# Opening of the first graph layer rearranged: masks loaded apart, logit vectors from a product, slope taken behind the maximum

## The edit

- The second load of weights is cut in two: the transposed masks (h_t, 256 KB) come in a load of their own, ahead of the rest (448 KB).
- s_rep and the columns of the node and edge vectors in the projection come from one product of W transposed with the vectors on TensorE, copied out by ScalarE; VectorE formed them before.
- The count of each edge's members, and the mask MX built on it, stand ahead of the logits.
- The maximum is taken of the logits before the leaky slope; the slope follows while TensorE transposes the maximum. The reduced maximum is multiplied by -1 and by -0.2, and the smaller product is the bias.
- The aggregate takes two more-than-feature columns: the ones column and h @ a_ge, so the edge's score comes out of the same sum. The split in three bf16 parts reads PSUM directly.
- Half of the first degree products moves ahead of the transposes of the exponentials; fillers (`unread`) there and further on are fewer. The reciprocal of beta is taken before the first difference; the flag, its transpose and `valid` come earlier.

```diff
+                eng.dma_start(c["h_t"], w0[:, W0_FIRST:W0_FIRST + HALF]).then_inc(h_in, 16)
+                eng.dma_start(w0_s[:, W0_FIRST + HALF:], w0[:, W0_FIRST + HALF:]).then_inc(w0_in, 16)
...
# tensor
-                unread(18, 7)
+                unread(14, 7)
+                eng.wait_ge(w0a_in, 16)
+                nc.tensor.matmul(bank[6][:, 0:P + 4], c["w_t"], c["vectors"], start=True, stop=True)\
+                    .then_inc(k_["multiplied"], 1)
+                unread(4, 7)
...
-                unread(3, 7)
-                eng.wait_ge(ln0["ready"], 1)
-                eng.wait_ge(k_["weights"], 4)
-                nc.tensor.matmul(bank[5], s_rep[:, :], hT[:, :], start=True, stop=True).then_inc(k_["s"], 1)
-                eng.wait_ge(w0a_in, 16)
-                for tt in range(TT):
-                    mm = nc.tensor.matmul(bank[tt][:, 0:258], hT[:, columns_of(tt)], c["proj"], start=True, stop=True)
-                    if tt % 2 == 1:
-                        mm.then_inc(k_["proj"], 1)
-
-                unread(4, 7)
-                eng.wait_ge(k_["alpha_max"], 1)
-                nc.tensor.transpose(bank[5][0:1, 0:P], amax[:, :], ident[:, :]).then_inc(k_["top_p"], 1)
+                unread(1, 7)
+                eng.wait_ge(k_["weights"], 2)
                 eng.wait_ge(k_["const"], CONSTS)
                 eng.wait_ge(k_["mask_t"], 1)
                 nc.tensor.matmul(bank[6], ones2[:, :], MT[:, :], start=True, stop=True).then_inc(k_["count"], 1)
-                eng.wait_ge(k_["proj_s"], 3)
-                unread(1, 0)
-                eng.wait_ge(k_["top_row"], 1)
-                nc.tensor.matmul(bank[5][:, P:P + 1], mrow[0:1, :, :].rearrange("p a e -> p (a e)"), neg_one[0:1, :],
-                                 start=True, stop=True).then_inc(k_["top_n"], 1)
+                unread(1, 7)
+                eng.wait_ge(ln0["ready"], 1)
+                nc.tensor.matmul(bank[5], s_rep[:, :], hT[:, :], start=True, stop=True).then_inc(k_["s"], 1)
+
+                def projected(tt):
+                    return nc.tensor.matmul(bank[tt][:, 0:260], hT[:, columns_of(tt)], c["proj"], start=True, stop=True)
+                projected(0)
+                projected(1).then_inc(k_["proj"], 1)
+                projected(2)
+                eng.wait_ge(k_["alpha_max"], 1)
+                nc.tensor.transpose(bank[5][0:1, 0:P], amax[:, :], ident[:, :]).then_inc(k_["top_p"], 1)
+                projected(3).then_inc(k_["proj"], 1)
...
+                eng.wait_ge(k_["top_row"], 1)
+                nc.tensor.matmul(bank[5][:, P:P + 2], mrow[0:1, :, :].rearrange("p a e -> p (a e)"), slopes[:, :],
+                                 start=True, stop=True).then_inc(k_["top_n"], 1)
...
-                unread(5, 0)
+                eng.wait_ge(k_["proj_s"], 3)
+                unread(1, 0)
+                eng.wait_ge(k_["top_v"], 1)
+                eng.wait_ge(adj_in[0], 16)
+                degrees_of(0, 0)
                 eng.wait_ge(k_["alpha_exp"], 1)
                 for tt in range(TT):
                     mm = nc.tensor.transpose(bank[6][:, columns_of(tt)], LG[:, columns_of(tt)], ident[:, :])
...
-                                              start=j == 0, stop=j == T - 1)
+                        mm = nc.tensor.matmul(bank[0][half(d), 0:F + 2], alT[:, tt, half(par)], hW[:, j, 0:F + 2],
+                                              start=j == 0, stop=j == T - 1)
...
                 neighbours(0)
-                eng.wait_ge(k_["top_v"], 1)
-                degrees(0)
+                degrees_of(0, 1)
...
-                unread(1, 6)
...
-                eng.wait_ge(k_["scored"], 1)
-                unread(2, 6)
# scalar
+                eng.wait_ge(k_["multiplied"], 1)
+                nc.scalar.copy(s_rep[:, :], bank[6][:, 0:P]).then_inc(k_["weights"], 1)
+                nc.scalar.copy(c["proj"].rearrange("p (a f) -> p a f", a=2)[:, :, P:P + 2],
+                               bank[6][:, P:P + 4].rearrange("p (a f) -> p a f", a=2)).then_inc(k_["weights"], 1)
# vector
-                eng.wait_ge(w0a_in, 16)
-                st.did(nc.vector.tensor_tensor(w_prod[:, 0, :], c["w_dup"], c["node"], ALU.mult))
...
-                eng.wait_ge(w0_in, 16)
+                eng.wait_ge(h_in, 16)
                 nc.vector.tensor_scalar(MT[:, :], c["h_t"], 0.0, None, ALU.is_gt).then_inc(k_["mask_t"], 1)
                 eng.wait_ge(k_["mask_t"], 1)
+                eng.wait_ge(k_["count"], 1)
+                nc.vector.scalar_tensor_tensor(MX[:, :], bank[6], 0.0, MT[:, :], ALU.is_equal, ALU.max)\
+                    .then_inc(k_["mask_x"], 1)
...
                 st.did(nc.vector.tensor_tensor(LG[:, :], bank[5], NT[:, :], ALU.min))
                 st.wait()
+                nc.vector.tensor_reduce(amax[:, :], LG[:, :], X, ALU.max).then_inc(k_["alpha_max"], 1)
                 st.did(nc.vector.scalar_tensor_tensor(LG[:, :], LG[:, :], 0.2, LG[:, :], ALU.mult, ALU.max))
-                st.wait()
-                nc.vector.tensor_reduce(amax[:, :], LG[:, :], X, ALU.max).then_inc(k_["alpha_max"], 1)
...
-                nc.vector.tensor_copy(namax[:, :], bank[5][:, P:P + 1]).then_inc(k_["top_v"], 1)
+                nc.vector.tensor_reduce(namax[:, :], bank[5][:, P:P + 2], X, ALU.min).then_inc(k_["top_v"], 1)
...
-                st.did(nc.vector.reciprocal(asum[:, :], bank[0][:, F:F + 1]))
-                st.wait()
-                nc.vector.tensor_scalar(aggx[:, 0:F], bank[0][:, 0:F], asum[:, :], None, ALU.mult)\
-                    .then_inc(k_["agg_out"], 1)
-                eng.wait_ge(k_["agg_out"], 1)
-                st.did(nc.vector.tensor_scalar(geb[:, :], aggx[:, 0:F], 0.0, -1.0, ALU.max, ALU.add))
-                st.did(nc.vector.scalar_tensor_tensor(gprod[:, :], bank[0][:, 0:F], asum[:, :], c["ge"], ALU.mult,
-                                                      ALU.mult, accum_out=aggx[:, F:F + 1]))
...
-                split(slice(0, F + 1), k_["g_f"])
+                nc.vector.reciprocal(asum[:, :], bank[0][:, ONE:ONE + 1]).then_inc(k_["inverse"], 1)
+                eng.wait_ge(k_["inverse"], 1)
+                st.did(nc.vector.tensor_scalar(G[:, 0, 0:F + 1], bank[0][:, 0:F + 1], asum[:, :], None, ALU.mult))
+                st.did(nc.vector.tensor_scalar(geb[:, :], bank[0][:, 0:F], asum[:, :], 0.0, ALU.mult, ALU.max))
+                st.wait()
+                nc.vector.scalar_tensor_tensor(ar[:, 0:F + 1], bank[0][:, 0:F + 1], asum[:, :], G[:, 0, 0:F + 1],
+                                               ALU.mult, ALU.subtract).then_inc(k_["rest_f"], 1)
+                nc.vector.scalar_tensor_tensor(G[:, 1, 0:F + 1], bank[0][:, 0:F + 1], asum[:, :], G[:, 0, 0:F + 1],
+                                               ALU.mult, ALU.subtract).then_inc(k_["g_f"], 1)
+                eng.wait_ge(k_["rest_f"], 1)
+                eng.wait_ge(k_["g_f"], 1)
+                nc.vector.tensor_tensor(G[:, 2, 0:F + 1], ar[:, 0:F + 1], G[:, 1, 0:F + 1], ALU.subtract)\
+                    .then_inc(k_["g_f"], 1)
...
                 st.did(nc.vector.tensor_scalar(beta[:, :, :], ex2[:, 0, :, :], 1.0, None, ALU.add))
+                st.wait()
+                nc.vector.reciprocal(beta[:, :, :], beta[:, :, :]).then_inc(k_["beta"], 1)
                 diff(0)
-                st.wait()
-                nc.vector.reciprocal(beta[:, :, :], beta[:, :, :]).then_inc(k_["beta"], 1)
```

More of the change, by code:

```diff
@@ L46 @@
 X, XY = mybir.AxisListType.X, mybir.AxisListType.XY
-W0_COLS = dict(proj=258, w_dup=F, node=F, gn=F, ge=F, h_t=HALF, h_nat=T * E, fc=2 * P, av=P, fcb=1)
-W0_FIRST = 258 + 4 * F
+W0_COLS = dict(proj=260, w_t=P, vectors=P + 4, h_t=HALF, h_nat=T * E, fc=2 * P, av=P, fcb=1)
+W0_FIRST = 260 + P + P + 4
 W1_COLS = dict(w1a=P, w1b=P, w2=P, w2t=P, w3t=P, b1=1, b2=1, b2_row=F, iv=F, b_out=F,
@@ L308, in gnn_stack @@
         NN, sc = (sb(n, [P, T, E], scope=l0) for n in ("NN", "sc"))
-        ne, cnt, p_n, nmx, zacc = (sb(n, [P, T], scope=l0) for n in ("ne", "cnt", "p_n", "nmx", "zacc"))
+        ne, cnt, nmx, zacc = (sb(n, [P, T], scope=l0) for n in ("ne", "cnt", "nmx", "zacc"))
         valid, beta, wgt = (sb(n, [P, T, SLOTS], scope=l0) for n in ("valid", "beta", "wgt"))
@@ L316, in gnn_stack @@
         slot = sb("slot", [P, 1], scope=l0)
-        hW, hWi = sb("hW", [P, T, F + 1], scope=l0), sb("hWi", [P, T, F], scope=l0)
+        hW, hWi = sb("hW", [P, T, F + 3], scope=l0), sb("hWi", [P, T, F], scope=l0)
+        EDGE, ONE, NODE = F, F + 1, F + 2
         alT = sb("alT", [P, TT, P], scope=l0)
-        aggx, ar = sb("aggx", [P, F + 2], scope=l0), sb("ar", [P, F + 2], scope=l0)
+        ar = sb("ar", [P, F + 2], scope=l0)
         G = sb("G", [P, 3, F + 2], bf16, scope=l0)
-        geb, exg, he, gprod = (sb(n, [P, F], scope=l0) for n in ("geb", "exg", "he", "gprod"))
+        geb, exg, he = (sb(n, [P, F], scope=l0) for n in ("geb", "exg", "he"))
         heT = sb("heT", [F, P], scope=l0)
@@ L337, in gnn_stack @@
         CHUNK = 2
```

(95 more changed lines are left out.)

29 lines of the change are left out of this document (5 added, 24 removed).

## What the kernel has to compute

```python
h = x @ W
s = leaky_relu(h @ a_node, 0.2)
alpha = softmax(where(H.T > 0, s[:, None, :], NEG), axis=-1)      # B, E, N
agg = einsum('ben,bnf->bef', alpha, h)
beta = sigmoid((h @ a_gn)[:, None, :] + (agg @ a_ge)[:, :, None])
all_he = elu(beta * h + (1 - beta) * agg)                         # B, E, N, F
industry = einsum('nm,bmf->bnf', adj / max(adj.sum(-1), 1), x @ W_ind)
se = attn_scores(elu(agg))            # attn_scores(f) = tanh(f @ fcW + fcb) @ av
coefs1 = softmax(where(H > 0, se, NEG), axis=-1)
g = einsum('bne,benf->bnf', coefs1, all_he)
# out: industry and g, mixed by a softmax over their attn_scores
```

## Baseline

| | |
|---|---|
| time, median of 3 (lowest to highest) | 231.55 us (231.42 to 232.1) |
| profiled execution: its own time, span of its slowest core | 232.29 us, 230.8 us |
| spans of the eight cores | 228.6 to 230.8 us |
| mean granted clock of TensorE, profiled core (of the others) | 0.987 (0.993 to 0.998) |
| busy share of the span: PE, DVE, ACT, POOL | 92%, 72%, 50%, 14% |
| exponential of the logits on ACT (L757), start and length | 16.78 us, 0.72 us |
| first layer in the span | 0 to about 71 us |

### Its profile

How to read it: one execution, slowest core, us unless ns; L and a number is a source line. 1 busy time by engine, 2 the same in 40 slices (tenths; PEclk the granted TensorE clock), 3 DMA queues, 4 the chain that set the end, 5 groups by cost and what they waited for, 6 DMA issues and landing times.

```text
span 230.8 us, 6836 instructions; the slowest of 8 cores (228.6 to 230.8 us)
## 1 busy us (share of the span) xinstructions
PE 211.8 (92%) x2513; PEld 153.8 (67%) x2513; DVE 167.3 (72%) x431; ACT 116.4 (50%) x316; POOL 33.1 (14%) x64
## 2 busy tenths in 40 slices
PE   7969999899998999999999997899899987999891
PEld 7847656577777666667489886777555544678650
DVE  2566598887946998868986686888776678757551
ACT  2341127035436862513644589999965546564300
POOL 6050045768800400000000000000000000000000
PEclk9997999999999999999999999999999999999997
DMA  5999500000000297000000000000029900000001
GB/s 141 271 305 344 191 3 4 6 0 3 0 3 1 48 182 139 0 0 4 4 3 3 3 0 3 3 3 0 3 97 277 351 9 0 3 0 3 0 4 54
DMA packets 2198, 14.23 MB, mean 62 GB/s; under 512 B 240, under 2 KB 496, under 8 KB 880
## 3 DMA queue, kind: packets, MB, share of 16 engines
q1 hardware_dynamic: 2016, 11.64, 16.1%
q0 software_dynamic: 144, 2.10, 5.3%
HBM read 15.57 MB, written 0.26 MB: 69 GB/s over the span
## 4 chain that ended last, share of the span: by engine, by line
PE 67%; DVE 12%; issue 8%; ACT 5%; DMA 4%; POOL 1%; DVEq 1%; SPq 0%; ACTq 0%; POOLq 0%
PE ps L1120 9%; PE ps L1435 5%; PE ps L673 4%; DMA w_s<-w 4%; PE ps L1798 4%; PE ps L1846 4%; PE ps L1896 3%; PE ps L1462 3%; PE ps L1336 3%; PE ps L1835 3%; PE ps L1479 2%; ACT adjM L1577 2%; DVE picks L2012 2%; PE ps L1826 2%; PE ps L1093 2%
## 5 line engine op out<-in xcount | busy, mean ns | idle before, releaser
L1577 ACT ACTIVATE adjM<-ps,nmax 128x128 f32<-128x128 f32 x64 | 22.7, 384 | 2.1 <-DVE nmax L1662 2.1
L1120 PE MATMUL ps<-adjT,hn 128*64 128x256 f32 x192 | 21.8, 382 | 0.0
L179 PE MATMUL ps<-ones 128*128 128x128 f32 x116 | 19.6, 321 | 1.6 <-POOL ones L465 1.6
L179 PEld LDWEIGHTS ps<-ones 128*128 128x128 f32 x116 | 17.5, 229 | 4.6 <-issue 4.5
L1120 PEld LDWEIGHTS ps<-adjT,hn 128*64 128x64 f32 x192 | 13.3, 137 | 7.4 <-issue 1.0
L1577 ACT ACTIVATION_READ_ACCUMULATOR adjM<-ps,nmax 128x1 f32 x64 | 14.4, 225 | 0.0
L501 POOL TENSOR_TENSOR dd<-dd,beta 128x640 f32<-128x640 f32 x8 | 10.9, 1370 | 21.0 <-DVE beta L955 14.6
L1354 DVE SCALAR_TENSOR_TENSOR picks<-picks 128x512 f32<-128x512 f32 x16 | 10.3, 687 | 3.9 <-PE ps L1798 3.9
L1479 PE MATMUL ps<-ident,adjM 128*128 128x128 f32 x64 | 9.8, 278 | 3.4 <-DVE adjM L1670 3.3
L1346 ACT ACTIVATE picks<-ps,w_s 128x512 f32<-128x512 f32 x16 | 10.1, 684 | 5.4 <-PE ps L1336 5.4
L1662 DVE TENSOR_REDUCE nmax<-ps 128x4 f32<-128x512 f32 x16 | 10.9, 687 | 1.9 <-PE ps L1468 1.9
(11 more groups left out here) (333 smaller groups left out, 482.1 us busy)
## 6 DMA issues: line engine op xcount, KB each, us to landing
adjT<-adj_t SPq DMA_DIRECT2D x8, 1024.0 KB, 13.8
adj<-adj_n POOLq DMA_DIRECT2D x1, 2048.0 KB, 17.4
w_s<-w SPq DMA_DIRECT2D x1, 1701.0 KB, 23.2
w_s<-w SPq DMA_DIRECT2D x1, 704.5 KB, 8.9
w_s<-w SPq DMA_DIRECT2D x1, 257.0 KB, 3.1
xs<-x SPq DMA_DIRECT2D x1, 256.0 KB, 2.9
out<-adj SPq DMA_DIRECT2D x2, 128.0 KB, 2.2
```

The lines of the kernel that those rows point to most:

```text
L179: nc.tensor.matmul(bank[b][:, 0:P], ones[:, :], ones[:, :], start=True, stop=True)
L1120: mm = nc.tensor.matmul(hid_in[a][half(par), :], hn[:, q, :], adjT[:, q, at:at + HALF // 2], start=False, stop=q == T - 1, skip_group_chec ...
L1577: nc.scalar.activation(Pb[:, s % 2, par, i, :], bank[2 * (s % 2) + par][:, i * COLS:(i + 1) * COLS], ACT.Exp, bias=top_g[:, s, par, i:i + ...
```

## On the chip

Run time went up by 3.2%.

The kernel took 239.65 us (median of 4 runs, 238.84 to 240.59) against 231.82 us for the kernel before; the ratio of the times is 1.0319, 95% interval 1.0277 to 1.0361. It is slower by 3.2%. The profiled execution took 238.84 us, its slowest core 237.2 us. The forecast was 227.0 us.

The account below looks back on a forecast made before the run. A serial chain of waits up to 28 us was taken as the bound, with TensorE not short of time. Gains of 1.7, 0.5, 1.8, 0.9 and 0.5 sum to 5.4, less 0.9 for the clock: 4.5, so 227.0 us (225.0 to 229.3).

Parts of the forecast that it names:

- An earlier opening is handed on nearly whole.: Behind the opening, VectorE, GpSimd and then TensorE carry the chain with little slack, so an earlier opening passes on nearly whole.
- The clock.: The clock may still fall, now on transposes, aggregate and adjacency products, which are real work; 0.9 us taken off.
- The terms of the sum.: Four opening terms: about 1.7 us at the logits, 0.5 at the slope, 1.8 at the transposes, 0.9 at division and split.
- the slope behind the maximum: Slope (0.69) leaves the path to the maximum; the next reduction would have waited some 0.2 anyway: about 0.5 us gained.
- The wait of the transposes for fillers: Transposes behind the exponential waited for fillers until 19.35; one filler and two degree products replace them: about 1.8 us gained.
- Division and split: After the aggregate, four dependent steps instead of seven: 2.33 us down to an estimated 1.4, a gain of 0.9.
- The way to the other side.: First adjacency chunk lands late, half clock covers the products behind it, all is lost: 232.5 us; slower was given 0.03.
- The reciprocal of beta ahead of the first difference.: Taking this reciprocal earlier may give another 0.5 us to GpSimd.

## Looking back

### Why the prediction was wrong

The main cause of the outcome: the quicker opening brought TensorE to the end of the instructions that it had while the next 16 KB of them had not come. It stood still for 2.5 to 3.6 us, and its clock was halved for 7 to 27 us, from about that moment on, while it had real work to do (the clock records of the eight cores). With the same TensorE queue and only the later loads held back, out of the way of two such packets of instructions, the changed kernel took 227.16 us instead of 239.65.

- *"An earlier opening is handed on nearly whole."* This is the step that failed. The profile before has no wait for instructions at the first products with the selection masks (the slot products), near whose end the same block runs out, because the instructions were there in time: on core 0 the packet came at 18.9 us and the slot products began at 21.4. But that margin was small: a packet of the changed kernel was followed by TensorE's next work 2.4 to 2.9 us later, which makes 21.3 to 21.8 us on core 0, and by an estimate from the rows (20 products ahead of the end of the 80) the block ran out there at about 22.3, 0.5 to 1.0 us later.

  The change shortened the way to that point and took twenty products, mostly fillers, out of the queue ahead of it. The packet came no earlier for that: 20.9 to 22.7 us over the eight cores, 18.9 to 20.8 before. That such waits exist could be read before the change: at a later place, at 34 us, TensorE of the kernel before stood still for 0.65 to 0.93 us on cores 3, 5 and 6, ended by no semaphore and 2.3 to 2.6 us behind a packet of instructions.

  The Trainium skill, page "Runtime: NRT & Kernel Launch", section "Instruction fetch mechanics", says that instructions are streamed in 16 KiB blocks of 256 through the engine's own DMA queue. The packets of 16 KB here agree, and with twenty instructions more at the head of the queue the standstill moved by exactly twenty. The same section gives TensorE room for 2048 instructions and calls a crossing mostly hidden; here TensorE ran out behind 206 products with as many weight loads, and the crossing cost 2.5 to 3.6 us beside the loads. With the loads out of the way the most that a crossing cost up to 56 us was 0.54 us, which agrees. Where the two differ, the measurement decides.
- *The clock.* I took 0.9 us off for a fall to half speed on real work. The mechanism was named and its size missed by far, as I read it from the 4 us at 0.57 that core 4 had before. Core 4 ran at half speed from about 22 to 49 us. Its span grew by 6.4 us although its slot products began 5.1 us earlier, so 11.5 us were lost behind them: 2.5 of standstill, and the rest in the stretch of the half clock.

  The fall comes from the standstill, not from the missing fillers. With the third and fourth adjacency chunk and the last weights held until the aggregate was done, and the fillers as few, the clock stayed at 1.00 through the opening and up to 32 us. With a standstill of 2.7 to 2.9 us made by hand on top of that, it fell to 0.50 on all eight cores, and the time rose by 5.6 us (3.5 by the ratios). The Trainium skill, page "TensorE: Matmul & The Clock Gate", section "HAM oscillation — how this bites in real kernels", describes work that is throttled again behind waits for loads; the trace agrees for a wait for instructions.
- *The terms of the sum.* On core 4, from which they were read, their sum held: 4.9 us up to the slot products, and these began 5.1 us earlier (24.63 to 19.54). One by one: the logits were put 1.7 us earlier and came 2.0 earlier (12.29 to 10.31 us). From the start of the logits to the end of the exponential the kernel gained 1.0, where the slope behind the maximum was to give 0.5. The wait of the transposes for fillers was put at 1.8 and gave 1.2: it counted the whole time from the exponential's end to the fillers' end, and the transposes start some 0.4 us behind the exponential even with nothing ahead of them (0.38 on the other seven cores before, 0.42 after). Division and split were to shrink from 2.33 to 1.4 us and took 1.68.

  But core 4 was the latest core of the kernel before, and two of the terms were largely its own. On the other seven the logits changed by 1.1 us at most, three of them later than before, and no filler held the transposes. Their slot products began 1.0 to 2.7 us earlier; the mean gain of the eight was 2.2 us, not 4.9.
- *The total.* With the loads out of the way the kernel took 227.16 us, and the forecast was 227.0. The nearness is partly luck: on five of the eight cores the slot products gained less than half of the 4.9 us, and of the 4.9 us against the kernel before in the same session (232.06) a part came from behind the opening: between a core of either kernel, both with the loads held and both at full clock throughout, 2.0 of 4.1 us lay ahead of the slot products.
- *The way to the other side.* I named the first adjacency chunk coming late, and 232.5 us. The chunk was there: the degree products ahead of the transposes began 0.17 us behind the engine's last work, on all eight cores. The loads did harm, but to the instructions, and 7 us more than I allowed.
- *The reciprocal of beta ahead of the first difference.* It can't be told in the changed kernel, since the difference there waits for a gather at half clock; it was not run alone.

How sure is the link to the loads? Holding 3.8 MB of them until the aggregate was done brought the packet from 20.9 to 18.6 us on core 4 and from 21.4 to 18.0 on core 6, with the same queue. The same hold, put into the kernel before, made a standstill of 1.9 to 2.8 us on seven cores between 30 and 38 us, this time behind a later packet of instructions that came while the held loads ran or as they ended; that kernel became 2.6% slower. What stays open is why the first packet of the changed kernel, whose need came earlier, arrived later than that of the kernel before on every core, by 0.2 us (core 4) to 3.8 us (core 0): no run shows when a packet is asked for.

### What to carry to other kernels

When a stage full of short instructions is to start earlier while large loads are in flight, look in the DMA view for the packets of instructions, on every core, and compare them with the moment at which the engine will be there. A gap that ends in "issue" and moves with the count of instructions is a wait for them; holding back loads that aren't needed yet takes it away, but check the next block's place too. Price a standstill of TensorE of some 2 us in a busy stretch with the work at half clock behind it, not with its own length. And read the terms of a sum on several cores: the slowest core can owe its place to chance.

### What the runs showed of the hardware

- TensorE can wait for its own instructions. The start of a packet of 16 KB was followed by the engine's next work 2.4 to 2.9 us later on the eight cores of the changed kernel, and 2.2 to 2.7 us later at the second place when the loads were held once. The place went by the count of instructions: twenty more of them moved it by exactly ten products.
- A standstill of 2.5 to 3.6 us behind a stretch at full clock went with a fall of the clock to 0.50 on every core, and the engine then worked almost without a pause for 7 to 27 us before it was back at 1.00. The length of a standstill alone doesn't settle it. In the changed kernel with the loads held until the aggregate was done, 1.0 to 1.4 us left the clock alone on five of six cores. In the kernel before with these loads held, and the last weights held once more, until the second group of slot products, pieces of 0.6 to 1.0 us were followed by a fall on three cores, and 1.2 us on another was not. With twenty instructions more at the head of the queue 1.1 us on core 6 went with one.
- Which core is hit longest differs from one execution to the next: core 4 (237.2 us) in one of the changed kernel, core 2 (237.8 us) in another.
